# A decoder block's feed-forward stage with tokens on partitions, weights as the moving operand, and the second low-rank matrix inside the down product

## The chip, the core and the metric

The kernel runs on one core of a Trainium2 chip. The metric is device time in microseconds (us), the median of several executions. The engines are TensorE (PE in the profile; its weight loads are PEld), VectorE (DVE), ScalarE (ACT), GpSimd (POOL) and SyncE (SP), which here only issues DMAs. Each engine runs its own list of instructions in order and waits on semaphores for the others.

## What is computed

A pre-norm decoder block on x of shape 8 x 128 x 512 in float32: a masked mixing layer with GELU, a cross attention with 32 query and 8 key heads, and a feed-forward layer, each added to x after a layer norm. The change touches only the last:

```python
def _qlora_linear(x, wq, A, B):
    w = jnp.tile(wq, (1, 4))
    return x @ w.T + (x @ A.T @ B.T) * 0.5
gate = silu(_qlora_linear(x, w1q, a1, b1))      # 512 -> 1376, rank 2
up = _qlora_linear(x, w3q, a3, b3)              # 512 -> 1376, rank 2
x = x + _qlora_linear(gate * up, w2q, a2, b2)   # 1376 -> 512, rank 2
```

Because each weight is a tile repeated four times, the kernel first adds the four 128-wide quarters of x and multiplies the sum by the 128 x 1376 core of a weight, and it adds the four 344-wide quarters of gate * up before the down product. The low-rank sums (gate * up) @ a2.T need all 1376 columns.

## The kernel before, in words

Every large product is made of three products of float32r numbers: high times high, low times high, high times low, where the low part is what is left of a float32 after its rounding (helper `three`, lines 263 to 265). Splitting a value takes one ACT copy (high) and one DVE or POOL subtraction (low).

The feed-forward stage has two halves of 512 tokens. `up` (PE) makes a tile of hidden units by tokens: the stationary operand is a block of 128 (or 88) columns of a weight, `g1_h`, `g1_l`, `g3_h`, `g3_l`, and the moving operand is the 512 tokens of `xs_h`, `xs_l`. A half has UPS = 12 such tiles (three row groups of 128, 128 and 88 by four quarters), so there are 24 calls of 8 matmuls of 512 columns: three for each of the two weights and two that add the low-rank part (line 660). ACT takes the silu (`silu`, line 984), DVE multiplies (`gate_up`, line 1316), POOL adds the quarters into `gsum` (line 1571). For the second low-rank product DVE weighs each tile with a column of `a2c` and adds it up in a PSUM bank for each rank (`weigh`, lines 1329 and 1333); ACT and POOL take a share of it aside. `lora_out` then sums over the hidden units by two float32 matmuls with a selecting matrix in each half (lines 668, 670). `down_rows` and `down_lora` make 8 blocks of 128 tokens of the result, 9 matmuls and one low-rank matmul (line 693) each, and DVE adds x (`add_out`, line 1362).

The order on each engine is that in which the code issues: a loop over the 24 tiles with `down_rows` put between them on PE, and DVE, ACT and POOL loops to match. DVE runs `gate_up(i)` before `weigh(i - 1)`. PE's loop waits for `gated` of two tiles back.

The stage's weights are loaded by SP while the last eight slots of the attention run (a slot is one block of 128 tokens for one key head): in lines 445 to 449 once the last attention projections are done, and in lines 452 to 455 the down weights `g2_raw` and `bd_raw`. ACT rounds the down weights in `down_hi`, in slot 64, between norm work and `norm_c(5)` and ahead of the last copy `o_h` (line 934) of the attention. That copy feeds the subtraction `o_l` on DVE (line 1234) and then the last output product of the attention on PE.

## Time and profile before

| | us |
|---|---|
| median of 3 runs | 707.75 (707.51 to 708.44) |
| the profiled execution's own time | 709.52 |
| its span, first to last instruction | 707.7 |
| first matmul of `up` | 631.96 after the span's start |
| last matmul of the kernel begins | 704.03 |

All times inside the kernel below are us after the span's start. A row of instructions gives start, duration, engine, line, operation, operands; a bracket at its end tells how long the engine was idle before it and what ended that. The start-to-start distance of neighbouring rows is the rate at which an engine takes instructions, which for PE, DVE and ACT is shorter than the duration, since neighbours overlap.

### The profile page before, as it was taken

What the parts mean: (1) busy time and instruction counts of PE and PEld (TensorE: products, weight loads), DVE (VectorE), ACT (ScalarE), POOL (GpSimd) and SP (SyncE); (2) the same over time, 40 slices, a digit from 0 to 9 for tenths busy, and PEclk for the clock granted to TensorE, in tenths of its full rate; (3) what the DMA queues carried; (4) which work ended last, traced back from release to release, by engine and by line L of the source; (5) the groups of instructions that cost most, each with busy time, mean ns of one, the idle gap of its engine ahead of it and who ended that gap; (6) DMA issues with size and microseconds to landing.
All of it is one profiled execution on the core that took longest, in us unless ns stands there. A gap on an engine that the chain in (4) does not pass through costs nothing.

```text
span 707.7 us, 11825 instructions
## 1 busy us (share of the span) xinstructions
PE 700.2 (99%) x3634; PEld 585.0 (83%) x3634; DVE 482.8 (68%) x1294; ACT 320.9 (45%) x941; POOL 353.3 (50%) x304
## 2 busy tenths in 40 slices
PE   9999999999999999999999999999999999999998
PEld 7788888888888888888888888888888888866775
DVE  5978676566666665666657656676656668769966
ACT  5875534443433343434344434343434346865432
POOL 1599743363654442636443425364524345648543
PEclk9999999999999999999999999999999999999999
DMA  8433311011211010102110101111101015000011
GB/s 303 141 90 104 90 31 31 16 45 30 75 45 31 18 31 26 45 30 60 45 45 16 30 30 45 30 45 45 61 16 31 1 41 164 0 1 1 0 60 60
DMA packets 19775, 35.51 MB, mean 50 GB/s; under 512 B 2651, under 2 KB 3931, under 8 KB 19731
## 3 DMA queue, kind: packets, MB, share of 16 engines
q1 hardware_dynamic: 19731, 35.01, 16.2%
q8 instruction: 17, 0.28, 0.2%
q14 instruction: 27, 0.22, 0.1%
HBM read 32.91 MB, written 2.10 MB: 49 GB/s over the span
## 4 chain that ended last, share of the span: by engine, by line
PE 93%; DVE 3%; POOL 2%; ACT 1%; issue 1%; DMA 0%; DVEq 0%; SPq 0%; ACTq 0%
PE ps L263 26%; PE ps L265 26%; PE ps L264 26%; PE ps L583 7%; PE ps L594 4%; PE ps L660 2%; PE ps L636 1%; POOL xres L1426 1%; POOL rstd L1420 1%; PE ps L570 1%; DVE o_l L1234 1%; ACT pr L950 0%; PE ps L489 0%; DVE xT_l L1089 0%; DMA stg<-in_stream 0%
## 5 line engine op out<-in xcount | busy, mean ns | idle before, releaser
L1491 POOL TENSOR_TENSOR pr<-pr,rc 128x512 f32<-128x512 f32 x64 | 66.7, 1042 | 277.3 <-DVE rc L1274 277.3
L897 ACT CAST pT_h<-ps 128x512 fp32r<-128x512 f32 x64 | 37.6, 587 | 241.0 <-PE ps L594 241.0
L1222 DVE TENSOR_TENSOR pT_l<-ps,pT_h 128x512 fp32r<-128x512 f32 x64 | 44.3, 692 | 101.1 <-ACT pT_h L897 101.1
L263 PE MATMUL ps<-wo_h,o_h 128*128 128x512 f32 x256 | 106.0, 414 | 1.5 <-DVE o_l L1234 1.2
L1431 POOL TENSOR_TENSOR qr<-qr,rot 128x512 f32<-128x512 f32 x80 | 102.5, 1289 | 3.8 <-DVE rot L1166 3.7
L263 PE MATMUL ps<-xT_h,wq_h 128*128 128x512 f32 x256 | 104.1, 406 | 0.0
L950 ACT ACTIVATE pr<-pr,nmx 128x128 f32<-128x128 f32 x256 | 100.0, 395 | 2.9 <-DVE nmx L1253 2.8
L265 PE MATMUL ps<-wo_h,o_l 128*128 128x512 f32 x256 | 100.4, 392 | 0.0
L264 PE MATMUL ps<-wo_l,o_h 128*128 128x512 f32 x256 | 100.2, 391 | 0.0
L265 PE MATMUL ps<-xT_h,wq_l 128*128 128x512 f32 x256 | 100.1, 391 | 0.0
L264 PE MATMUL ps<-xT_l,wq_h 128*128 128x512 f32 x256 | 99.7, 389 | 0.0
L583 PEld LDWEIGHTS ps<-qr 128*128 128x128 f32 x512 | 66.9, 191 | 5.2
L1161 DVE TENSOR_TENSOR qr<-ps,cst 128x512 f32<-128x512 f32 x80 | 55.3, 691 | 17.8 <-PE ps L265 15.8
L583 PE MATMUL ps<-qr 128*128 128x128 f32 x512 | 67.4, 274 | 0.0
L1253 DVE CUSTOM_DVE_ANT_0 pr<-ps,maskq 128x128 f32<-128x128 f32 x256 | 58.6, 285 | 0.0
L263 PEld LDWEIGHTS ps<-wo_h,o_h 128*128 128x128 f32 x256 | 48.2, 188 | 11.7 <-DVE o_l L1234 2.9
L265 PEld LDWEIGHTS ps<-wo_h,o_l 128*128 128x128 f32 x256 | 48.1, 188 | 10.6
L265 PEld LDWEIGHTS ps<-xT_h,wq_l 128*128 128x128 f32 x256 | 48.0, 188 | 10.4
L1164 DVE TENSOR_TENSOR rot<-ps,cst 64x512 f32<-64x512 f32 x80 | 55.4, 693 | 1.1
L1166 DVE TENSOR_TENSOR rot<-ps,cst 64x512 f32<-64x512 f32 x80 | 54.7, 684 | 1.1
L264 PEld LDWEIGHTS ps<-wo_l,o_h 128*128 128x128 f32 x256 | 48.3, 189 | 8.6 <-issue 0.2
L264 PEld LDWEIGHTS ps<-xT_l,wq_h 128*128 128x128 f32 x256 | 48.3, 189 | 8.5
(156 smaller groups left out, 1522.8 us busy)
## 6 DMA issues: line engine op xcount, KB each, us to landing
stg<-in_stream SPq DMA_DIRECT2D x92, 256.0 KB, 2.6
xres<-in_x SPq DMA_DIRECT2D x8, 256.0 KB, 8.7
out<-ost SPq DMA_DIRECT2D x7, 256.0 KB, 2.1
first_w<-in_stream SPq DMA_DIRECT2D x4, 256.0 KB, 5.7
spm<-in_spmask SPq DMA_DIRECT2D x1, 1024.0 KB, 8.6
g_raw<-in_w1q SPq DMA_DIRECT2D x1, 688.0 KB, 3.7
g_raw<-in_w3q SPq DMA_DIRECT2D x1, 688.0 KB, 4.0
bg_raw<-in_bg_rows SPq DMA_DIRECT2D x1, 516.0 KB, 6.2
```

The source lines that it names most:

```text
L263: pe.matmul(dst, a_hi, b_hi, start=first, stop=False)
L264: pe.matmul(dst, a_hi, b_lo, start=False, stop=False)
L265: return pe.matmul(dst, a_lo, b_hi, start=False, stop=last)
L583: mm = pe.matmul(scores[:, n % 2, h, :], qr[:, n // 4 % 2, 1 + h, cols], qr[:, n // 4 % 2, 0, cols], start=True, stop=True)
L950: last = act.activation(pr[:, n % 2, h, :], pr[:, n % 2, h, :], ACT.Exp, bias=nmx[:, n % 2, h:h + 1], scale=-1.0, accum_out=rs[:, n % 2, h ...
L1161: dve.tensor_tensor(qr[:, half % 2, e, :].rearrange("p (b s) -> p b s", b=4), src, table(0, DK, cosT), ALU.mult)
L1164: dve.tensor_tensor(dst[0:h], src[h:DK], table(h, DK, sinT), ALU.mult)
L1166: dve.tensor_tensor(dst[h:DK], src[0:h], table(0, h, sinT), ALU.mult).then_inc(rope_mul, 1)
L1222: dve.tensor_tensor(pT_l[:], ps[:, 4, :], f(pT_h[:]), ALU.subtract).then_inc(pT_lod, 1)
L1253: last = dve.tensor_tensor_reduce(pr[:, n % 2, h, :], scores[:, n % 2, h, :], maskq[:, b, :], -1.0, HIGHEST, ALU.add, ALU.min, nmx[:, n % ...
L1431: pool.tensor_tensor(qr[:, half % 2, e, :], qr[:, half % 2, e, :], rot[:, t % 2, :], ALU.add)\
L1491: pool.tensor_tensor(pr[:, n % 2], pr[:, n % 2], rc[:, n % 2, :].rearrange("p (h a) -> p h a", a=1) .to_broadcast([P, HG, P]), ALU.mult).t ...
```

## The change

The product is turned around. `up(s)` has 32 steps, four quarters by eight blocks of 128 tokens: the tokens (`xs_h`, `xs_l`, `u_s`) are stationary, and 344 columns of the weights move. A result has tokens on partitions and 344 hidden units along the row. The two PSUM results sit in banks s % 2 and 2 + s % 3. `gate_up` multiplies inside the PSUM bank; ACT copies the product out (`copy_gate`), to `gsum` for the first quarter and to `gate` for the others, and POOL adds. The low-rank sums now run along a row: DVE's `weigh` makes, for each rank, one `tensor_tensor_reduce` of the PSUM product with a row of a2, which must be present on all 128 partitions (`a2_first`, `a2_second`). `sum_parts` adds the four partial sums into columns 344 and 345 of `gsum`. PE then transposes the 3 x 128 columns of `gsum` (`transpose_g`), ACT and DVE split the result (`split_g`), and `down_all` makes the down product with nine matmuls: the two low-rank rows are rows 88 and 89 of the last group, and b2 lies beside w2 in `g2_raw`. `lora_out`, `down_lora`, `lsec`, `lora` and ACT's and POOL's share in weighing go. In the diff FQ is 344, FT 3, EXT 90.

```diff
+        a2_first = sb(r1, "a2_first", [P, FF])
...
+        a2_second = sb(r2, "a2_second", [P, FF])
...
-            sp.dma_start(a2c[:], a2_cols).then_inc(in_ff[3], 16)
+            for r, row in enumerate((a2_first, a2_second)):
+                for i in range(FT * 4):
+                    at_row = i % 4 * FQ + i // 4 * P
+                    rows = min(P, FQ - i // 4 * P)
+                    sp.dma_start(row[0:1, at_row:at_row + rows], a2_cols[0:rows, i, r:r + 1].rearrange("p o -> o p"),
+                                 allow_slow_non_contiguous=True).then_inc(in_ff[3], 16)
+            sp.wait_ge(in_ff[3], RANK * FT * 64)
+            for k in range(7):
+                if k:
+                    sp.wait_ge(in_a2, RANK * 16 * k)
+                for row in (a2_first, a2_second):
+                    sp.dma_start(row[1 << k:2 << k, :], row[0:1 << k, :]).then_inc(in_a2, 16)
...
-            sp.dma_start(bd_raw[:], b2_rows).then_inc(in_ff[2], 16)
+            sp.dma_start(g2_raw[FQ - (FT - 1) * P:EXT, FT - 1, :], b2_rows[0:RANK]).then_inc(in_ff[2], 16)
...
-                    pe.wait_ge(gated, i - 1)
-                halves = ((0, g1_h, g1_l, bg_s, bg_lod), (1, g3_h, g3_l, bu_s, bu_lod))
-                for s, w_h, w_l, _, _ in halves:
-                    three(pe, ps[0:rows, 2 * s + i % 2, :], w_h[:, cols], w_l[:, cols], xs_h[:, toks],
-                          xs_l[:, toks], True, False)
...
+                if s >= 2:
+                    pe.wait_ge(sild, s - 1)
+                first, second = ps[:, s % 2, 0:FQ], ps[:, 2 + s % 3, 0:FQ]
+                three(pe, first, xs_h[:, toks], xs_l[:, toks], g1_h[:, cols], g1_l[:, cols], True, False)
+                if s >= 3:
+                    pe.wait_ge(weighed, s - 2)
+                    pe.wait_ge(copied, s - 2)
+                three(pe, second, xs_h[:, toks], xs_l[:, toks], g3_h[:, cols], g3_l[:, cols], True, False)
...
+                pe.matmul(first, u_s[:, toks], bg_s[:, cols], start=False, stop=True)
+                pe.matmul(second, u_s[:, toks], bu_s[:, cols], start=False, stop=True).then_inc(gu, 1)
+
+            def transpose_g(b):
...
+                pe.wait_ge(gsd, 3 * (b + 1))
+                pe.wait_ge(vd, b + 1)
+                if b >= 1:
+                    pe.wait_ge(gs_lod, b)
+                for t in range(FT):
+                    cols = slice(t * P, (t + 1) * P)
+                    mm = pe.transpose(ps[:, 5, cols], gsum[:, b % 2, cols], ident)
+                mm.then_inc(gtr, 1)
...
+            def down_all(b):
+
+                if b == 0:
+                    pe.wait_ge(g2_lo, FT)
+                elif b < B - 1:
+                    pe.wait_ge(outd, b)
+                pe.wait_ge(gs_hid, b + 1)
+                dst = ps[:, out_bank[b], :]
+                for t in range(FT):
+                    hi = gs_h[0:rows_of(t), b % 2, t * P:(t + 1) * P]
+                    pe.matmul(dst, hi, g2_h[0:rows_of(t), t, :], start=(t == 0), stop=False)
+                    pe.matmul(dst, hi, g2_l[0:rows_of(t), t, :], start=False, stop=False)
+                pe.wait_ge(gs_lod, b + 1)
+                for t in range(FT):
+                    mm = pe.matmul(dst, gs_l[0:rows_of(t), b % 2, t * P:(t + 1) * P],
+                                   g2_h[0:rows_of(t), t, :], start=False, stop=(t == FT - 1))
+                mm.then_inc(down, 1)
...
+            for s in range(STEPS):
+                b, j = s // 4, s % 4
+                up(s)
...
+                if b >= 1 and j == 1:
+                    transpose_g(b - 1)
+                if b >= 1 and j == 3:
+                    down_all(b - 1)
+            transpose_g(B - 1)
+            down_all(B - 1)
...
+            def copy_gate(s):
+
+                b, j = s // 4, s % 4
+                act.wait_ge(gated, s + 1)
...
+                act.copy(dst, ps[:, 2 + s % 3, 0:FQ]).then_inc(copied, 1)
+
+            def split_g(b):
+                act.wait_ge(gtr, b + 1)
+                if b >= 2:
+                    act.wait_ge(down, b - 1)
...
+                act.copy(gs_h[:, b % 2, :], ps[:, 5, 0:FT * P]).then_inc(gs_hid, 1)
...
+            def gate_up(s):
+                dve.wait_ge(sild, s + 1)
+                second = ps[:, 2 + s % 3, 0:FQ]
+                dve.tensor_tensor(second, second, sil[:, s % 2, :], ALU.mult).then_inc(gated, 1)
+
+            def weigh(s):
+
+                b, j = s // 4, s % 4
+                dve.wait_ge(copied, s + 1)
+                if s:
+                    dve.wait_ge(weighed, s)
+                for r, row in enumerate((a2_first, a2_second)):
+                    last = dve.tensor_tensor_reduce(prod[:, r, :], ps[:, 2 + s % 3, 0:FQ],
+                                                    row[:, j * FQ:(j + 1) * FQ], LORA_SCALE, 0.0, ALU.mult,
+                                                    ALU.add, vpart[:, b % 2, r, j:j + 1])
+                last.then_inc(weighed, 1)
...
+                dve.tensor_reduce(gsum[:, b % 2, FQ:FQ + RANK], vpart[:, b % 2], AX.X, ALU.add).then_inc(vd, 1)
...
+            dve.wait_ge(in_a2, RANK * 16 * 7)
+            dve.wait_ge(in_ff[3], RANK * FT * 64)
+            for s in range(STEPS):
+                b, j = s // 4, s % 4
+                gate_up(s)
+                if s:
+                    weigh(s - 1)
+                if b >= 1 and j == 0:
+                    sum_parts(b - 1)
+                if b >= 2 and j == 1:
+                    add_out(b - 2)
+                if b >= 1 and j == 2:
+                    split_g(b - 1)
```

POOL's loop adds the quarters of each step with j > 0, with no other work in it. ACT's `down_hi` has two copies where it had three.

SP, the loads behind the attention. Before, lines 448 to 454:

```order
L448 DMA bu_raw<-in_bu_rows 96x1376
L449 DMA a2c<-in_a_cols 128x24
L452 DMA g_raw<-in_w2q 128x2x512 [waits womm]
L454 DMA g_raw<-in_w2q 88x512
```

After, the same place (in_a_cols is the a2 table in HBM here; a_first and a_second are the new rows of a2):

```order
L430 DMA bu_raw<-in_bu_rows 96x1376
L435 DMA a_first<-in_a_cols 1x128x1 x8
L435 DMA a_first<-in_a_cols 1x88x1 x4
L435 DMA a_second<-in_a_cols 1x128x1 x8
L435 DMA a_second<-in_a_cols 1x88x1 x4
L442 DMA a_first<-a_first 1x16x86 [waits in_ff3]
L442 DMA a_second<-a_second 1x16x86
L442 DMA a_first<-a_first 2x1376 [waits in_a2]
...
L442 DMA a_first<-a_first 64x1376 [waits in_a2]
L442 DMA a_second<-a_second 64x1376
L445 DMA g_raw<-in_w2q 128x2x512 [waits womm]
```

The load of one small table has become 24 gathers and seven rounds of two copies, each round waiting for the one before, and the down weights' load stands behind them.

PE, in the second half. Before, from the end of one `up` over `lora_out` to the next:

```order
L660 MATMUL ps<-u_s,bg_s 128x512
L660 MATMUL ps<-u_s,bu_s 128x512
L668 MATMUL ps<-lora,cst 96x512 [waits l_first]
L670 MATMUL ps<-lora,cst 96x512 [waits l_second]
L263 MATMUL ps<-xs_h,g_h 128x512 [waits gated]
L264 MATMUL ps<-xs_l,g_h 128x512
L265 MATMUL ps<-xs_h,g_l 128x512
L263 MATMUL ps<-xs_h,g_h 128x512
```

After, the end of `up(4b+1)`, `transpose_g(b-1)` and the head of `up(4b+2)`:

```order
L657 MATMUL ps<-bg_s,u_s 128x344
L658 MATMUL ps<-bu_s,u_s 128x344
L669 MATMUL ps<-cst,gsum 128x128 [waits gs_lod,vd,gsd]
L669 MATMUL ps<-cst,gsum 128x128 x2
L261 MATMUL ps<-g_h,xs_h 128x344 [waits sild]
L262 MATMUL ps<-g_l,xs_h 128x344
L263 MATMUL ps<-g_h,xs_l 128x344
L261 MATMUL ps<-g_h,xs_h 128x344 [waits copied,weighed]
```

The two products of `lora_out` have gone, and in each block PE comes to a transposition that waits for DVE's vd, POOL's gsd and DVE's gs_lod.

DVE, around the same place. Before:

```order
L1316 TENSOR_TENSOR gate<-ps,sil 128x512 [waits gsd,l_dve,sild]
L1333 SCALAR_TENSOR_TENSOR ps<-gate,a2c,ps 128x512 [waits l_dve,gated]
L1316 TENSOR_TENSOR gate<-ps,sil 128x512 [waits gsd,prodd,l_dve,sild]
L1333 SCALAR_TENSOR_TENSOR ps<-gate,a2c,ps 128x512 [waits l_dve,gated]
L1333 SCALAR_TENSOR_TENSOR ps<-gate,a2c,ps 128x512 [waits l_dve]
L1316 TENSOR_TENSOR gsum<-ps,sil 128x512 [waits l_dve,gs_lod,sild]
```

After, steps 4b and 4b+1 (ISA is the `tensor_tensor_reduce`, then the read of its sum):

```order
L1247 TENSOR_TENSOR ps<-ps,sil 128x344 [waits sild]
L1256 ISA prod,vpart<-ps,a_first 128x344 [waits weighed,copied]
L1256 ISA vpart 128x1
L1256 ISA prod,vpart<-ps,a_second 128x344
L1256 ISA vpart 128x1
L1265 TENSOR_REDUCE gsum<-vpart 128x2 [waits gtr,weighed]
L1247 TENSOR_TENSOR ps<-ps,sil 128x344 [waits sild]
L1256 ISA prod,vpart<-ps,a_first 128x344 [waits weighed,copied]
L1256 ISA vpart 128x1
L1256 ISA prod,vpart<-ps,a_second 128x344
```

`sum_parts`, which gives vd, stands behind `gate_up(4b)` and the two reductions of step 4b - 1.

## Rows read from the trace of the kernel before

**Rows 1.** The page's chain of work that ended last, by engine.

```profile
PE 93%; DVE 3%; POOL 2%; ACT 1%; issue 1%; DMA 0%; DVEq 0%; SPq 0%; ACTq 0%
```

**Rows 2.** PE's timeline: start, duration, line; of value products, then the feed-forward stage.

```profile
567.79 0.28 PE L263 MATMUL ps<-wv_h,cT_h 128*128 128x256 f32 x1
...
569.22 0.40 PE L263 MATMUL ps<-pT_h,ve_h 128*128 128x512 f32 x1
...
631.96 0.40 PE L263 MATMUL ps<-xs_h,g_h 128*128 128x512 f32 x1
...
681.79 0.40 PE L263 MATMUL ps<-xs_h,g_h 128*128 128x512 f32 x1
...
693.04 0.40 PE L263 MATMUL ps<-g_h,gs_h 128*128 128x512 f32 x1
...
698.49 1.02 PE L668 MATMUL ps<-lora,cst 128*96 128x512 f32 x2
...
704.03 0.39 PE L693 MATMUL ps<-bd_s,v_s 96*128 96x512 f32 x1
```

**Rows 3.** The chain in order of time: start, us on it, what.

```profile
639.99 0.44 PE ps L570 x4
...
698.65 0.86 PE ps L668 x2
```

**Rows 4.** Groups by line and shape: count, busy us, mean ns, idle before.

```profile
L968 ACT CAST ve_h<-ps 128x128 fp32r<-128x128 f32 x32 | 8.5, 266 | 44.2 <-PE ps L265 44.2
...
L1253 DVE CUSTOM_DVE_ANT_0 pr<-ps,maskq 128x128 f32<-128x128 f32 x256 | 58.6, 285 | 0.0
...
L1274 DVE RECIPROCAL rc<-rs 128x4 f32<-128x4 f32 x64 | 11.4, 178 | 53.1 <-ACT pr L950 52.9
...
L1571 POOL TENSOR_TENSOR gsum<-gsum,gate 128x512 f32<-128x512 f32 x12 | 16.2, 1349 | 16.4 <-DVE ps L1333 6.3 <-DVE gate L1316 5.6 <-DVE ps L1329 3.7
```

**Rows 5.** DVE's timeline in an attention slot.

```profile
610.52 0.28 DVE L1253 CUSTOM_DVE_ANT_0 pr<-ps,maskq 128x128 f32<-128x128 f32 x1
...
611.36 0.69 DVE L1222 TENSOR_TENSOR pT_l<-ps,pT_h 128x512 fp32r<-128x512 f32 x1
611.96 0.68 DVE L1067 BATCH_NORM_STATS2 stats<-xres 128x6 f32<-128x512 f32 x1
```

**Rows 6.** Handing over from PE to ACT to DVE: their timelines at the first tiles.

```profile
634.07 0.60 ACT L984 ACTIVATE sil<-ps 128x512 f32<-128x512 f32 x1 [1.05 <-PE ps L660]
634.77 0.69 DVE L1316 TENSOR_TENSOR gsum<-ps,sil 128x512 f32<-128x512 f32 x1 [0.72 <-ACT sil L984]
...
635.44 0.39 PE L660 MATMUL ps<-u_s,bu_s 96*128 96x512 f32 x1
...
635.87 0.60 ACT L984 ACTIVATE sil<-ps 128x512 f32<-128x512 f32 x1 [1.20 <-PE ps L660]
636.50 0.69 DVE L1316 TENSOR_TENSOR gate<-ps,sil 128x512 f32<-128x512 f32 x1 [1.04 <-ACT sil L984]
```

**Rows 7.** Timelines at the end of the attention: ACT's down weights, ACT's last o_h, PE's last product.

```profile
622.91 1.04 ACT L921 CAST g_h<-g_raw 128x1024 fp32r<-128x1024 f32 x1
...
625.96 0.59 ACT L934 CAST o_h<-ps 128x512 fp32r<-128x512 f32 x1
...
628.79 0.79 PE L263 MATMUL ps<-wo_h,o_h 128*128 128x512 f32 x1
```

**Rows 8.** SP's timeline, two issues that follow each other.

```profile
590.62 0.44 SPq L449 DMA_DIRECT2D a2c<-in_a_cols  x1
591.11 0.49 SPq L452 DMA_DIRECT2D g_raw<-in_w2q  x1
```

**Rows 9.** The page's DMA issues: count, KB each, median us from issue to landing.

```profile
stg<-in_stream SPq DMA_DIRECT2D x92, 256.0 KB, 2.6
...
out<-ost SPq DMA_DIRECT2D x7, 256.0 KB, 2.1
...
g_raw<-in_w1q SPq DMA_DIRECT2D x1, 688.0 KB, 3.7
```

More of the change, by code:

```diff
@@ L372, in out_cols, with rows_of @@
             return [slice(p * D // parts, (p + 1) * D // parts) for p in range(parts)]
-        def up_of(i):
-            t = i % UPS // 4
-            return i // UPS, t, i % 4, min(P, FQ - t * P)
-        def alone(i):
-            return i % 2 == 0 or i % UPS == UPS - 1
-        def weighed(i):
-            return sum(2 if alone(j) else 1 for j in range(i + 1))
-        def aside(i):
-            return sum(not alone(j) for j in range(i + 1))
-        def added(i):
-            return sum(not alone(j) and j % UPS != 1 for j in range(i + 1))
+        def rows_of(t):
+            return P if t < FT - 1 else EXT
         loop_slots = range(FIRST, FIRST + BODY)
@@ L689, in down_lora, with up @@
[L689 to L694 removed]
+            def up(s):
+                b, j = s // 4, s % 4
+                cols = slice(j * FQ, (j + 1) * FQ)
+                toks = slice(b * S, (b + 1) * S)
+                if s == 0:
+                    pe.wait_ge(g_lo, 4)
+                if b % 4 == 0 and j == 0:
+                    pe.wait_ge(xs_lod, b // 4 + 1)
+                if s >= 2:
[6 more added lines that the diff above has]
+                three(pe, second, xs_h[:, toks], xs_l[:, toks], g3_h[:, cols], g3_l[:, cols], True, False)
+                if b % 4 == 0 and j == 0:
+                    pe.wait_ge(u_lod, b // 4 + 1)
+                if s == 0:
+                    pe.wait_ge(bg_lod, 1)
+                    pe.wait_ge(bu_lod, 1)
+                pe.matmul(first, u_s[:, toks], bg_s[:, cols], start=False, stop=True)
+                pe.matmul(second, u_s[:, toks], bu_s[:, cols], start=False, stop=True).then_inc(gu, 1)
@@ L944, in slot @@
                     norm_c(B - 4)
-                    for i in range(3):
+                    for i in range(2):
                         down_hi(i)
@@ L1014, in split_v, with silu @@
-            def split_v(hf):
-                act.wait_ge(vm, hf + 1)
-                if hf == 1:
-                    act.wait_ge(down, 4)
-                act.mul(v_s[:], ps[0:STK, v_bank[hf], :], LORA_SCALE).then_inc(v3_hi, 1)
+                act.mul(u_s[:, cols], ps[0:STK, u_bank[hf], :], LORA_SCALE).then_inc(u_hid, 1)
+            def silu(s):
+                act.wait_ge(gu, s + 1)
+                if s >= 2:
+                    act.wait_ge(gated, s - 1)
+                act.activation(sil[:, s % 2, :], ps[:, s % 2, 0:FQ], ACT.Silu).then_inc(sild, 1)
@@ L1357, in add_out, with sum_parts, split_g @@
+            def sum_parts(b):
+                dve.wait_ge(weighed, 4 * b + 4)
+                if b >= 2:
+                    dve.wait_ge(gtr, b - 1)
+                dve.tensor_reduce(gsum[:, b % 2, FQ:FQ + RANK], vpart[:, b % 2], AX.X, ALU.add).then_inc(vd, 1)
+            def split_g(b):
+                dve.wait_ge(gs_hid, b + 1)
+                dve.tensor_tensor(gs_l[:, b % 2, :], ps[:, 5, 0:FT * P], f(gs_h[:, b % 2, :]), ALU.subtract)\
+                   .then_inc(gs_lod, 1)
             def add_out(b):
```

333 lines of the change are left out of this document (71 added, 262 removed).

## The prediction, made before the changed kernel was run

> **What bounds the kernel now.** I read the chain that ended last first: PE holds 93% of it [rows 1], so this is a kernel of matmuls placed end to end, and time goes or comes where PE does less or waits. Next I read PE's timeline of the feed-forward stage [rows 2]: it begins at 631.96 and its last matmul at 704.03. With one slot of 0.23 us for that last one the stretch is 72.3 us. From 681.79 to 693.04 six calls of `up`, 48 matmuls, take 11.25 us, 0.234 each. From 693.04 to 698.49 there are 24 down matmuls, 0.227 each. The float32 products of the low-rank parts are the dear ones: 0.86 us on the chain for one of 512 columns, and 0.44 for four transpositions, 0.11 each [rows 3]. The work of the stretch is then 192 x 0.234 = 45.0 (`up`), 80 x 0.227 = 18.2 (down with its low-rank matmul), 4 x 0.86 = 3.4 (`lora_out`), four such products again in `lora_in(1)` = 3.4, and three `transpose_c` at 0.44 = 1.3, in all 71.3. So PE waits for only 1.0 us of 72.3: the other engines are hidden, and the question for the change is whether they stay so.
>
> **PE's own work.** The nearest row to a matmul of 344 columns is the run of 12 with 256 columns between 567.79 and 569.22 [rows 2], 0.119 us each, every one with its own weight load. Between that and 0.234 at 512, 344 columns give 0.159 (bounds 0.119 and 0.234; I take the value in between since both ends lie on a line with the column count). There are 32 x 8 = 256 of them: 40.7 us, against 45.0, a gain of 4.3, which is the part of the third row group that was only 88 of 128 wide. Down falls from 80 to 72 matmuls: -1.8. `lora_out` goes: -3.4. `transpose_g` adds 24 transpositions at 0.11: +2.6. `lora_in` and `transpose_c` are as before. Sum -6.9, and if the old 1.0 of waits is also gone, PE could do the stretch in 64.4 us. All of this lies on the path.
>
> **The wait that is put in.** In each block PE runs `up(4b)`, `up(4b+1)`, and then `transpose_g(b-1)`, which needs `sum_parts(b-1)` of DVE. That stands behind `gate_up(4b)` in DVE's list, though it needs nothing from it, and `gate_up(4b)` needs PE's `up(4b)`. I count from the slot in which PE's `up(4b)` ends. The last product is complete 0.16 later (a duration of 0.39 to 0.40 against a slot of 0.234 [rows 2]). A handover from one engine to the next is 0.04 (635.83 to 635.87), 0.03 (636.47 to 636.50) and 0.10 (634.67 to 634.77) [rows 6]; I take 0.065. Silu on ACT: 0.266 at 128 columns [rows 4] and 0.60 at 512 [rows 6] give 0.45 at 344. DVE takes four 128-wide reductions with their reads in 0.84, 0.21 each, and a 512-wide operation in 0.60 [rows 5], so 0.43 at 344; the last one's result comes after its duration, 0.285 at 128 [rows 4] and 0.69 at 512 [rows 6], so 0.51. Step by step: silu starts at 0.225 and ends at 0.68; `gate_up` starts at 0.745; the two reductions of step 4b - 1 start at 1.175 and 1.605, the second ends at 2.115; `sum_parts` from 2.18, and with the 0.178 of the smallest DVE operation shown [rows 4] ends at 2.36; PE may go at 2.42. PE is there after one `up`, 8 x 0.159 = 1.27. It waits **1.15 us in each block**, with all that is queued behind it: the next two steps and the down product. POOL's sum is not the last to arrive: ACT's copy ends near 1.05, and 1.349 us at 512 columns [rows 4] give 0.91 at 344, so it is done near 2.0; it would decide from 1.25 us on.
>
> For the five middle blocks (b - 1 = 2 to 6) that is 5.75. In block 0 it is 0.75, as a short wait of `up(5)` for the three PSUM banks (0.6) comes first. Block 1 has `lora_in(1)` ahead of it, 3.4 us of PE work, and waits for nothing; but its down product waits 1.1 for ACT, which has `split_sum(1)` ahead of `split_g(1)`. For the other down products `split_g` is 0.16 late each (five, 0.8). At the end nothing is left to cover: the last transposition waits for the whole chain with both reductions of two steps, 1.6, and the last down product for ACT's copy, 0.75. In all 0.6 + 0.75 + 5.75 + 1.1 + 0.8 + 1.6 + 0.75 = 11.35. The stretch becomes 64.4 + 11.35 = 75.75, **3.4 us longer** than 72.3. With handovers of 0.04 throughout it is 2.6, with 0.10 it is 5.0. What follows the last matmul is as before.
>
> ACT's and DVE's lists are otherwise not full: a block costs DVE 4 x (0.43 + 0.86) + 0.18 + 0.60 + 0.47 = 6.4 us, of the 7.5 that PE's work in it takes. That the low-rank sums no longer use POOL and ACT costs nothing, as neither ended the chain.
>
> **The loads.** SP has 24 gathers and 14 copies ahead of the down weights. Issues follow each other by 0.49 [rows 8], so gathers start from 590.62 to 601.9. A DMA lands 1.95 after its issue apart from its bytes for loads (2.6 at 256 KB and 3.7 at 688 KB, 2.55 us for a MB), and 1.45 for stores from SBUF (2.1 less 0.65) [rows 9]. So the last gather lands at 603.4 to 603.9 if small pieces cost nothing more; no row shows pieces of 4 bytes, the upper end is 24 gathers one after another, 24 x 1.95 = 47 us, and I take 605, near the lower end, since the a2 table's own load of 128 small rows took only 0.44 to issue. A round is a handover, 0.49 for the second copy, and 1.45 to 1.95 plus bytes: 2.0 to 2.7, five of them 12, the sixth (352 KB) 2.75. The seventh starts at 619.8 and is not waited for by SP. The down weights are issued about 1 later, behind 0.7 MB of copies and with 0.7 MB of their own, 3.6 us of bytes: they land at about 626 (bounds 622 and 631 without slow gathers). ACT wants them at 622.91 [rows 7]. With them landing at L, ACT's two copies take 1.5, the norm 1.07, so `o_h` starts at L + 2.6 and not at 625.96; DVE's subtraction and PE's product follow 0.62 and 0.75 later, at L + 4.0. PE is free at 628.79 [rows 7]. The loss is L - 624.9: **1.1 us** at 626, nothing up to 624.9, 6 at 631.
>
> The Trainium skill, page DMA: Bandwidth & Descriptors, section Rules for kernel authors, says that a strided last dimension lowers to one descriptor per element. By that each gather is up to 128 pieces where a row of the trace has 128 small pieces in one issue. The time would be unchanged if pieces are cheap; if they are not, it is the third rival below. No row of this trace shows their price.
>
> **Sum.** +3.4 + 1.1 = +4.5. On the profiled execution's own 709.52 this is 714.0; on the median 707.75 it is 712.3, and I forecast that.
>
> **Rivals.** *The waits don't come, faster.* If DVE's chain is 1.15 us shorter than I put it, by quicker 344-wide reductions and handovers, PE finds vd there; the seven waits before transpositions but the last go (6.5), `up(5)` has no more wait (0.6): 68.65 against 72.3, -3.7. With 0 to 1.1 for the loads: 704.1 to 705.2. Against it: two operations of 344 columns and a silu can't end in 1.27 us by any row here. For it: PE's waits of the trace before were 1.0 in all, and the new form of low-rank sum is one nobody has timed here. Chance 0.13. A stretch between this and the forecast, within 0.2% (1.4 us, about what a measurement of this kernel can tell from no change): 0.09.
>
> *DVE's reductions are dearer.* They read two sources of which one is PSUM, 344 wide, and are followed by a read of the sum. The four of rows 5 hid it; if at 344 it takes 0.2 more for each, the wait in a block becomes 1.55 and a block costs DVE 8.0 us, over PE's 7.5. That adds 8 x 0.4 to 0.5: about 716. Chance 0.10.
>
> *The gathers are slow.* From L = 632 on PE loses 7 us or more in one piece at the end of the attention: 718.3 and up; each us of a gather's delay is one us of the kernel. Against it: small rows of a2 landed beside 2 MB of other loads. At the far bound (47 us) it would be near 748. Chance 0.12.
>
> The forecast itself, 709.5 to 717, has 0.56.
>
> **Range.** It reaches into the fast rival (half of it) and to the beginning of the slow gathers: 704.8 to 719.5, with some 0.17 left out. Faster 0.13; same 0.09; slower 0.56 + 0.10 + 0.12 = 0.78.
>
> **What would show it.** PE's rows in a block: slots of 0.159 for 344 columns; a wait before each first transposition of 1.0 to 1.3 that ends with DVE's small reduction; none before block 1's. PE's busy work in the stage down by 7. ACT idle before the first copy of the down weights, ended by a DMA, for 3 us. I am wrong if the transpositions don't wait, if POOL's sum ends their wait, if the matmuls at 344 take 0.19 or more, or if the down weights land before 624.9 or after 631.

## The result, and the profile after

| | median | executions | ratio to before |
|---|---|---|---|
| before | 707.70 us | 707.51 to 708.44 (4) | |
| after | 729.27 us | 728.3 to 729.37 (4) | 1.0297 [1.0282, 1.0312] |

The change makes the kernel 3.0% slower. The prediction had 712.3 with a range up to 719.5: the sign was right, the size was not, and what happened is its third rival, to which it gave 0.12.

The page of the kernel after (span 727.5, that execution's own time 729.33): busy time of PE, the clock that it was granted in 40 slices of 18.2 us, and the chain that ended last, by engine and by line.

```profile
PE 696.1 (96%) x3706; PEld 591.3 (81%) x3706; DVE 482.1 (66%) x1398; ACT 322.2 (44%) x968; POOL 339.3 (47%) x302
...
PE   8999999999999999999999999999999999478886
...
PEclk9999999999999999999999999999999999879999
...
PE 83%; SPq 5%; DMA 4%; POOL 2%; issue 2%; DVE 2%; ACT 1%; POOLq 0%; DVEq 0%; ACTq 0%
```

PE's share of the chain is 83% and no longer 93% [rows 1]. SP's issuing and DMAs, which had no share to speak of, hold 9%. PE's busy row has a hole in the 35th slice (618 to 637), and the clock is below full in that slice and in the next. SP's timeline of that stretch, start and duration of each issue:

```profile
588.53 8.66 SPq L435 DMA_DIRECT2D a_first<-in_a_cols  x12
597.24 11.07 SPq L435 DMA_DIRECT2D a_second<-in_a_cols  x12
609.71 0.59 SPq L442 DMA_DIRECT2D a_first<-a_first  x1
...
612.17 0.70 SPq L442 DMA_DIRECT2D a_first<-a_first  x1
...
628.49 0.51 SPq L442 DMA_DIRECT2D a_first<-a_first  x1
...
629.68 1.04 SPq L445 DMA_DIRECT2D g_raw<-in_w2q  x1
...
632.51 0.27 SPq L448 DMA_DIRECT2D g_raw<-in_b_rows  x1
```

The 24 gathers take 8.66 and 11.07 us to issue, 0.72 and 0.92 each, against the 0.49 of [rows 8]. Then seven rounds, which start at 609.71, 612.17, 614.93, 618.22, 621.82, 625.19 and 628.49. Only behind them are the down weights issued. ACT's first copy of them starts at 636.50, after 15.6 us of waiting for the DMA of `in_b_rows`. PE's timeline there:

```profile
623.63 3.60 PE L631 MATMUL ps<-xc,a_raw 128*96 128x512 f32 x8
640.36 0.79 PE L261 MATMUL ps<-wo_h,o_h 128*128 128x512 f32 x1 [13.13 <-DVE o_l L1178]
640.95 0.63 PE L262 MATMUL ps<-wo_l,o_h 128*128 128x512 f32 x1
...
645.64 0.49 PE L261 MATMUL ps<-g_h,xs_h 128*128 128x344 f32 x1
...
646.18 0.32 PE L263 MATMUL ps<-g_h,xs_l 128*128 128x344 f32 x1
646.34 0.32 PE L261 MATMUL ps<-g_h,xs_h 128*128 128x344 f32 x1
```

The last attention product starts at 640.36 in place of 628.79 [rows 7]. Its first matmuls follow each other by 0.43 us for 512 columns and not by 0.23: half clock, 1.2 GHz, up to about 646. From 640.36 to the stage's first matmul it is 5.28 us, where it was 3.17 before (628.79 to 631.96).

PE's waits from 600 us on: in total, times, longest.

```profile
PE ps L261 <- DVE o_l L1178: 14.0, 3, 13.1
PE ps L669 <- POOL gsum L1463: 6.1, 6, 1.4
PE ps L682 <- ACT gs_h L973: 1.6, 2, 1.1
PE ps L563 <- DVE xs_f L1173: 1.3, 1, 1.3
PE ps L669 <- DVE gsum L1265: 1.0, 1, 1.0
```

In the stage, PE waits 10.0 in ten pieces (the last four rows); shorter gaps aren't in this list. It lasts from 645.64 to 724.14 (the last three matmuls start at 723.44 and take 0.23 each): 78.5 us against 72.3 [rows 2].

**The sum.** Before's profiled execution was 2.1 us late from its start on (SP's issue of `in_w3q` is at 588.75 there and at 586.66 here), so marks of before count 2.1 less. The last attention product is then 13.7 late (640.36 + 2.1 - 628.79), the half clock behind it costs 2.1 (5.28 - 3.17), and the stage 6.2 (78.5 - 72.3). Together 22.0, less 2.1 for before's late start is 19.9, and the two profiled executions lie 19.8 apart (729.33 - 709.52).

### The profile page after: what moved, and what is told of

Its sections match the earlier page's. It is cut to its first block, busy times and chain, and to the rows that moved or that the text cites. A ratio compares the mean times of both kernels' runs of the same rounds, so it can differ in the third digit from the quotient of the medians.

```text
span 727.5 us, 12169 instructions
## 1 busy us (share of the span) xinstructions
PE 696.1 (96%) x3706; PEld 591.3 (81%) x3706; DVE 482.1 (66%) x1398; ACT 322.2 (44%) x968; POOL 339.3 (47%) x302
## 2 busy tenths in 40 slices
DMA packets 23061, 36.74 MB, mean 51 GB/s; under 512 B 5777, under 2 KB 7057, under 8 KB 23015
## 4 chain that ended last, share of the span: by engine, by line
PE 83%; SPq 5%; DMA 4%; POOL 2%; issue 2%; DVE 2%; ACT 1%; POOLq 0%; DVEq 0%; ACTq 0%
PE ps L261 23%; PE ps L263 23%; PE ps L262 23%; PE ps L576 7%; PE ps L587 3%; SPq L435 2%; DMA a_second<-a_second 2%; DMA spm<-in_spmask 1%; PE ps L682 1%; POOL gsum L1463 1%; POOL xres L1333 1%; PE ps L686 1%; PE ps L683 1%; SPq L442 1%; PE ps L669 1%
## 5 line engine op out<-in xcount | busy, mean ns | idle before, releaser
L1178 DVE TENSOR_TENSOR o_l<-ps,o_h 128x512 fp32r<-128x512 f32 x64 | 44.0, 687 | 30.8 <-ACT o_h L902 19.6
```

## The experiments

Kernels that were measured together share their runs of before; ratios are to those, with 95% intervals. "The chain" below is the 24 gathers and the seven rounds.

### Where 16 us at the end of the attention come from

**1. The chain in the kernel before.** The gathers and rounds of the changed kernel stand ahead of the down weights' loads of the kernel before, into rows that nobody reads.

```
+            for r, row in enumerate((a2_first, a2_second)):
+                for i in range(FT * 4): ... sp.dma_start(row[0:1, at_row:at_row + rows], ...)
+            sp.wait_ge(in_row, RANK * FT * 64)
+            for k in range(7): ... sp.dma_start(row[1 << k:2 << k, :], row[0:1 << k, :])
```

> The kernel before with nothing changed but that SP also issues the 24 gathers and the seven rounds of copies, to rows that nobody reads, behind the load of a2c and ahead of the down weights. Theory D: this part alone costs what it costs in the changed kernel, 13.7 of PE standing and about 2.1 of the low clock, 723.5. Rival F: 707.7, since the old stage is unchanged.

Measured: 724.77 (724.5 to 725.03) against 708.69, ratio 1.0222 [1.0204, 1.0241], +16.1. The waits of ACT and PE, and the window from 620 to 640 (busy time of PE, its weight loads, DVE, ACT and POOL; the last columns are the clock, the DMA share and GB/s):

```profile
ACT g_h L937 <- DMA bd_raw<-in_b_rows: 16.3, 1, 16.3
PE ps L266 <- DVE o_l L1250: 15.2, 3, 14.3
```

```profile
620.00:640.00 20.00, 7.58 (x27) 4.43 (x27) 3.37 (x8) 3.69 (x8) 2.86 (x2) 0.75 0.50 112
```

No instruction of the turned stage is in this kernel, and it loses 16.1 of the changed kernel's 21.6. So three quarters of the loss are SP's queue, and the fallen clock comes with it.

**2. One load per row.** Each row of `a2` is loaded from HBM into all 128 partitions by one DMA; gathers and rounds are gone, and the stage is the changed one.

```
-                for i in range(FT * 4): ... (24 gathers)
-            for k in range(7): ... (14 copies)
+                sp.dma_start(row[:], a2_cols[r:r + 1, :].to_broadcast([P, FF])).then_inc(in_ff[3], 16)
```

> The changed kernel with each row of a2 brought to all 128 partitions by one load that reads the same 5504 bytes of HBM 128 times, from a2 in its own layout, in place of gathers and rounds. Theory D: 713.5 (729.3 less 15.8), the down weights land before ACT wants them, and what is left above 707.7 is the stage's own 6.2 us of waits less 0.4. Rival F: 725 or more. Rival H (128 reads of one place in HBM are slow): the load takes over 20 us, and DVE or ACT waits for it, 720 or more.

Measured: 714.27 (714.16 to 715.66), ratio 1.0082 [1.0061, 1.0102]. SP's timeline:

```profile
589.43 0.44 SPq L431 DMA_DIRECT2D a_first<-in_a_cols  x1
589.92 0.49 SPq L431 DMA_DIRECT2D a_second<-in_a_cols  x1
590.45 0.43 SPq L434 DMA_DIRECT2D g_raw<-in_w2q  x1
```

A row of 5.4 KB from HBM, repeated into 128 partitions, issues as quickly as a plain load, and the down weights' loads stand 39 us earlier in the queue. ACT's copy of them no longer waits, PE's 13.1 is gone, the clock is 1.00 throughout. What is left, 5.6 us over before, is the stage.

**3. The rounds kept, the gathers not.** One contiguous load per row, and the seven rounds.

```
-                for i in range(FT * 4): ... (24 gathers)
+                sp.dma_start(row[0:1, :], a2_cols[r:r + 1, :]).then_inc(in_ff[3], 16)
```

> The changed kernel with one contiguous load for each row of a2 in place of the 24 gathers; the seven rounds of copies are kept. It splits the 12.5 us by which the down weights were later than I put them: gathers 6.8, rounds 4.0, last load 1.7. Theory D: the chain ends some 18 us earlier, the down weights land near 618 to 620, before ACT wants them: 713.5. If the rounds were the dear part (over 25 us), it would stay above 718. Rival F: 725 or more.

Measured: 717.3 (713.44 to 719.29), ratio 1.0111 [1.0069, 1.0152], the widest spread of all.

```profile
597.49 0.60 SPq L438 DMA_DIRECT2D a_first<-a_first  x1
...
618.68 0.51 SPq L438 DMA_DIRECT2D a_first<-a_first  x1
...
622.71 0.27 SPq L444 DMA_DIRECT2D g_raw<-in_b_rows  x1
```

The two small rows are issued at 590.01 and 590.46, and the first round starts 7.0 us later: they land beside some 2 MB of other loads. (The trace of before had the like: `a2c`, 12 KB, landed 7.3 us after its issue.) The rounds then take 21.2 to the seventh. ACT waits 4.3 us for the down weights and PE 1.8 in one piece for what comes of it. With plain loads in place of the gathers the chain lasts 29.9 us (590.01 to 619.88) where it was 41.2 (588.53 to 629.68). I had expected it some 18 us shorter, and 713.5; it is 11.3 shorter, and theory D's number wasn't reached. The rounds are its larger part, and without any gather they are still enough to make the down weights late.

**4. The down weights' loads first.** The three loads of the down weights are put ahead of the gathers; nothing else changes.

```
+            sp.dma_start(g2_raw[:, 0:FT - 1, :], ...)   # and two more, moved up
             for r, row in enumerate((a2_first, a2_second)):
                 for i in range(FT * 4): ...
-            sp.dma_start(g2_raw[:, 0:FT - 1, :], ...)
```

> The changed kernel with the loads of the down weights issued ahead of the 24 gathers and seven rounds of copies; nothing else differs. Theory D (the queue of SP: the down weights land 12.5 us later than I put them, PE then stands still for 13 us and works at the low clock afterwards): the whole 15.8 us go, 13.7 of standing and 2.1 of clock, from 729.3 to 713.5, plus up to 1.5 because DVE's first multiplication now waits for the last round, which lands near 633 us after the span's start: 713.5 to 715, granted clock 1.00 throughout, no idle time of ACT before its first copy of the down weights. Rival F (the turned stage itself costs the 21 us by its waits and its clock, the late weights only take up slack): 725 or more. Rival G (the gathers' late end is just moved on to DVE's first multiplication): 719 or more.

Measured: 719.03 (716.67 to 719.44), ratio 1.0134 [1.0108, 1.016], 4.8 more than with one load per row. The wait before the last product is gone, and another has come behind the first steps: waits of DVE and of PE.

```profile
DVE ps L1247 <- DMA a_second<-a_second: 3.0, 1, 3.0
...
PE ps L261 <- DVE vpart L1256: 2.3, 1, 2.3
```

The last round was issued at 632.45 and its data are wanted at the first weighing: this is rival G, at its 719. In the profiled executions the stage is 3.8 longer than kernel 2's (631.87 to 713.95, 82.1 against 78.3). Some 2.0 of that are waits: 2.3 more here, 0.4 less for `xs_f`. Another 1.7 is half clock: the last down product's nine matmuls take 3.9 (710.06 to 713.95) in place of 2.2. The rest of the 4.8 is a later start of the profiled execution, 1.1 (`in_w3q` is issued at 588.68 and at 587.56 in kernel 2). So the order of the queue alone isn't a remedy: with the chain in it, one of two readers is late.

**5. Useless products in the hole.** The changed kernel, with 15 float32 products of 128x512 where PE waits.

```
                 if n == SLOTS:
                     lora_in(0)
+                    for i in range(15):
+                        pe.matmul(ps[:, 0, :], ident, maskq[:, 0:4, :]..., start=True, stop=True)
```

> The changed kernel as it is (729.3), with 15 products of 128x512 columns of no use (a constant by a mask, into a free bank) put where TensorE idles for 13.1 us until the loads behind the gathers have landed. Nothing else changes, the loads land when they did. In the changed kernel the granted clock fell in that stretch (0.81 and 0.85 in two windows of 20 us) and the first 5.5 us of products behind it ran at 0.427 us per 512 columns. Theory C (the idle time also costs the clock, some 2.1 us): with the engine kept busy the clock stays at 1.00 and the time falls by 2.1, to 727.2, ratio 1.0268. Rival: the clock isn't what these products were slow for (operands, a cold array): no change, 729.3, and 0.427 still stands behind the wait. If the useless products outlast the wait, up to 0.5 is added.

Measured: 728.59 (726.87 to 730.24), ratio 1.028 [1.0258, 1.0302]. PE's timeline:

```profile
627.53 13.04 PE L701 MATMUL ps<-maskq,cst 128*128 128x512 f32 x30
641.27 0.50 PE L261 MATMUL ps<-wo_h,o_h 128*128 128x512 f32 x1 [0.70 <-DVE o_l L1181]
...
644.13 0.33 PE L261 MATMUL ps<-g_h,xs_h 128*128 128x344 f32 x1
```

The mechanism is as theory C has it: with PE at work through the hole, the product behind it runs at full clock, 2.86 us to the stage's first matmul in place of 5.28. The time fell by 0.7 only, inside the interval of both kernels, where theory C had 2.1: the clock behind the gap is shown by the rows, the gain in time is not. Two things stand against the gain of 2.4 in this execution: the loads landed 0.9 later (ACT's copy at 637.4 after 636.5, 0.4 of it a later start), and its stage took 79.3 in place of 78.5, as its last products ran at half clock. PE's window from 722 to 727 of this kernel:

```profile
722.00:727.00 5.00, 1.59 (x4) 0.68 (x3) 0.76 (x2) 0.00 (x0) 0.00 (x0) 0.50 0.15 52
```

The same window of the changed kernel has a clock of 1.00, with the same waits ahead of it (1.39 and 0.57). Why it fell in one and not in the other isn't settled here.

### What the turned stage itself costs

The base of these is kernel 2 (ratio 1.0082). Its waits in the stage are those of the changed kernel to 0.1 us, its stage lasts from 630.75 to 709.08, 78.3.

**6. Rank 0's weighing on 8 columns.** The weighing for the first of two ranks covers 8 of 344 columns; the rest of that low-rank sum is left out.

```
+                    n = FQ if r else 8
-                    last = dve.tensor_tensor_reduce(prod[:, r, :], ps[:, 2 + s % 3, 0:FQ],
+                    last = dve.tensor_tensor_reduce(prod[:, r, 0:n], ps[:, 2 + s % 3, 0:n],
```

> The kernel with one load per row (714.3), but VectorE's weighing for rank 0 covers 8 columns of the 344 in each step; the rest of that low-rank sum is left out. It takes some 0.4 us of VectorE's 0.51 away in each step and touches nothing of GpSimd's additions. It tells who ends the wait before the transposition: the profile names GpSimd's addition, while by the ends of the two, VectorE's small sum of partial sums is last, by 0.2 to 0.3. Theory V (VectorE last): each of seven waits falls by 0.2 to 0.3 until GpSimd's addition is last in its place, and at the two last ones by as much: 712.2 to 713, ratio 1.0055. Rival G (GpSimd last, as the profile names it): 714.3, no change. Rival K (VectorE is the bound of the whole stage): 0.4 in each of 29 steps, 11 off, 703 to 706.

Measured: 711.15 (710.6 to 713.44), ratio 1.0039 [1.0024, 1.0055], 3.0 less than its base by the ratios. One of the transpositions' waits, as PE's timeline has it; in the base the same one, at 663.24, waits 0.94:

```profile
664.02 0.55 PE L658 MATMUL ps<-cst,gsum 128*128 128x128 f32 x3 [0.61 <-POOL gsum L1452]
```

VectorE was last, though the profile names GpSimd: with some 0.4 us taken from VectorE, and GpSimd's addition where it was (it starts 0.04 before PE's last slot in both), this wait is 0.33 shorter. The seven before transpositions together fall from 7.1 to 4.3, more than the 0.2 to 0.3 each that I had expected, and then it is GpSimd's turn. A wait for two semaphores is put down to one of them, and this row named the wrong one.

**7. The sums transposed one step later.** `transpose_g(b-1)` behind `up(4b+2)`, the down product of a block behind `up(4b+8)`.

```
-                if b >= 1 and j == 1:
+                if b >= 1 and j == 2:
                     transpose_g(b - 1)
-                if b >= 1 and j == 3:
-                    down_all(b - 1)
+                if b >= 2 and j == 0:
+                    down_all(b - 2)
```

> This is the kernel that loads each row of the second low-rank matrix with one load (714.3, ratio to before 1.0082), with one edit: the sums of block b-1 are transposed one step later, after the gate and up products of step 4b+2 instead of 4b+1, and the down product of block b-1 is put back in the same way, to after step 4b+4. In that kernel's trace TensorE waits 1.0 before the transposition of block 0 and 0.94 before each of the next ones (4.7 in five or six), and two waits before the down product hold 1.6 together. Theory W (the rest of the loss stands in waits for the sums, placed too close behind the work that makes them): with 1.87 us more of products ahead of each transposition the waits of 1.0 and of 0.94 go, 5.7 in all, and the two waits of 1.4 and 0.6 behind the last block stay: 714.3 - 5.7 = 708.6, ratio 1.000 (0.998 to 1.003). Rival K (VectorE and not TensorE is the bound of this stage, the waits are only where it shows): VectorE is busy 6.6 to 7.3 of each 9.0 us there, so that it has no slack of its own; the wait comes back before the up products, as banks that are not yet read, and the time stays at 713 to 715.

Measured: 710.87 (710.01 to 712.43), ratio 1.0032 [1.0021, 1.0043]. PE's waits in it:

```profile
PE ps L671 <- ACT gs_h L963: 2.5, 3, 1.4
PE ps L260 <- DVE vpart L1246: 1.6, 5, 0.4
PE ps L552 <- DVE xs_f L1163: 1.3, 1, 1.3
```

All seven waits before transpositions are gone (7.1 us). 3.5 of that is in the time: 1.6 comes back in five waits for a PSUM bank that VectorE has not yet weighed, and 1.5 in down products (2.5 and another 0.6 for `gs_l`, where it was 1.6). Theory W holds for where the loss was, though not with its 708.6, and K for a part: VectorE's list is close enough to PE's to show next.

**8. Weighing and copy ahead of product and silu.**

```
-                gate_up(s)
                 if s:
                     weigh(s - 1)
+                gate_up(s)          # and copy_gate(s - 1) ahead of silu(s) on ScalarE
```

> Again the kernel with one load per row (714.3), with the order of two operations of a step exchanged on ScalarE and VectorE: the weighing of the gated values of step s-1 goes ahead of the product gate x up of step s on VectorE, and ScalarE's copy of step s-1 ahead of its silu of step s. Nothing is left out. Theory W: the last step of a block then has its sums one operation earlier: silu 0.46 on ScalarE and the product 0.52 on VectorE are no longer between the up product and the weighing, so the wait before a transposition (0.94 to 1.4, seven of them) falls by 0.3 to 0.5 each: 711 to 712.5. Rival: the chain product, copy, weigh, product of two engines (0.52 + 0.44 + twice 0.51, and three or four handovers, about 2.2) becomes longer than a step's 1.87 us on TensorE, 29 steps then cost 0.1 to 0.35 each: 717 to 724.

Measured: 710.41 (709.53 to 713.02), ratio 1.0025 [1.0014, 1.0036], 4.1 less than its base and more than I expected of it. The waits before transpositions shrink from 7.1 to 2.7 in two pieces; those before down products grow from 1.6 to 2.6 in seven. A block without a large wait takes 7.91 us (from one transposition at 671.32 to the next at 679.23), where the changed kernel's take 8.92, so the longer loop of two engines is not a bound. (This trace is of the slowest of twelve executions, 713.02: behind a wait of 1.91 for the last transposition it ran at half clock, while nine of the twelve were granted 0.999 or 1.000.)

**9 and 10. The orders together.** Both have kernel 7's placement, the split of the sums ahead of a step's silu and product, and two transpositions of normalised rows one step later; kernel 9 has also kernel 8's order.

```
-                if s in (1, 3, 6):
-                    transpose_c(B - 3 + (1, 3, 6).index(s))
+                if s in (1, 4, 7):
+                    transpose_c(B - 3 + (1, 4, 7).index(s))
```

> All reorderings together on the kernel with one load per row, nothing left out. Transposition of the sums one step later (alone: ratio 1.0032), weighing and copy ahead of product and silu (alone: 1.0025), and two new ones: the split of the transposed sums on ScalarE and VectorE goes ahead of the step's silu and product, and two of the normalised rows' transpositions go one step later, since TensorE waits 1.3 to 1.4 before the second of them in every kernel so far. Theory W (the rest of the loss is waits put in by where the operations stand): of the kernel with the weighing ahead, 710.4, the waits of 1.4 (transposition), 1.9 (last block's sums), 0.8 and 0.7, 0.6, 0.4 (blocks 2 to 5) go, 5.8, and a wait of 0.6 to 1.4 stays at each of the two last down products: 705 to 706.5, ratio 0.995 to 0.997, under the kernel before. Rival (VectorE's chain of product, copy, weighing sets the period of a step): it took 1.91 per step there in blocks 3 and 4 against TensorE's 1.87 to 1.98 with the block's share of the down product, so that waits that go come back elsewhere: 708.5 to 710.

> The same kernel, but with the product ahead of the weighing on VectorE and silu ahead of the copy on ScalarE, as in the changed kernel. Beside the kernel with the transposition of the sums one step later alone (ratio 1.0032, 710.9) it has the earlier split and the later transposition of normalised rows. Theory W: of that kernel's waits 1.34 (transposition), 1.36 (the down product of the last block but one) and 0.6 (two waits before down products) go: 707.6, ratio 0.9985; the five waits of 0.2 to 0.35 for banks that VectorE has not read, 1.6 in all, stay, and with them 1 to 1.6 of difference to the kernel with everything. Rival: the later split of the normalised rows only moves the wait of 1.34 to another step: 709 to 710.

Measured: kernel 9 712.0 (710.62 to 715.15), ratio 1.0043 [1.003, 1.0056]; kernel 10 708.96 (707.17 to 711.6), ratio 1.0007 [0.9993, 1.0021]. For kernel 9 I was wrong by 5.5 us: its waits before transpositions are gone, but its end is worse. PE's timeline, from the slowest of its six executions (715.15; the others 710.62 to 712.17):

```profile
701.81 0.47 PE L671 MATMUL ps<-g_h,gs_h 128*128 128x512 f32 x1 [1.84 <-ACT gs_h L963]
...
703.65 1.49 PE L675 MATMUL ps<-g_h,gs_l 128*128 128x512 f32 x3
```

ACT has the copy of step 30 ahead of the split there, and that copy waits for VectorE; the down product of block 6 waits 1.84 for the split, and from 702.8 on all but the last matmuls follow each other by 0.43, half clock: some twelve of 512 columns, 2.4 us more. The wait of 1.84 is in the program's order; the half clock is this execution's, and no trace is kept of one at the median. So the two orders don't gain together what they gain apart, and why the median is even 1.3 above kernel 8's by the ratios is shown only in part. In kernel 10 the first end is better and the last transposition waits instead:

```profile
PE ps L658 <- POOL gsum L1452: 1.7, 1, 1.7
PE ps L260 <- DVE vpart L1246: 1.6, 5, 0.4
```

Its twelve executions lie apart by the clock: the five granted 1.000 took 707.17 to 708.37, the seven granted 0.994 to 0.998 took 708.22 to 711.6. The trace is of one at 1.000, and its stage lasts 72.0 (630.32 to 702.27).

**11. Two down products at the end.** Kernel 10, with block 5's down product held back to behind the last step, in its own bank, and the last third of block 6's behind the last transposition.

```
-                if b >= 2 and j == 0:
+                if 2 <= b < B - 1 and j == 0:
                     down_all(b - 2)
-            down_all(B - 2)
+            down_all(B - 3)
+            down_hi(B - 2)
             transpose_g(B - 1)
+            down_lo(B - 2)
             down_all(B - 1)
```

> The kernel with the later transposition, the earlier split and the late weighing (709.0, ratio 1.0007), with its end filled: the down product of block 5 is held back from step 28 to behind the last gate and up products, into a bank of its own, so that TensorE has 3.5 us of down products between the last step and the transposition of block 7's sums in place of 2.1, and the last third of block 6's down product (0.7) goes behind that transposition. There the transposition waited 1.67 and the last down product 0.57. Nothing is left out. In a part of that kernel's executions (710 to 711.6 against 707.2 to 708.4) and in the profile of the one with the weighing ahead, the last 10 us ran at half clock, behind just such waits. Theory W: 1.4 of the 1.67 and the 0.57 go, 1.9 in all: 705.5 for an execution at full clock, 707 for the median, ratio 0.9955 to 0.998. Rival: VectorE has block 5's sum with the residual and its store behind the last weighing now, the end is its chain and not TensorE's, and nothing is gained: 709, ratio 1.0007.

Measured: 705.35 against 707.72, ratio 0.9963 [0.995, 0.9975] (704.61 to 705.7, but for one execution of six at 1158.99 with a granted clock of 0.56, which no other kernel showed and which isn't explained). It beats both kernels, as theory W had it. All of PE's waits from 620 us on, and its last matmuls:

```profile
PE ps L260 <- DVE vpart L1254: 1.8, 6, 0.4
```

```profile
697.34 0.47 PE L670 MATMUL ps<-g_h,gs_h 128*128 128x512 f32 x1
697.65 0.40 PE L671 MATMUL ps<-g_l,gs_h 128*128 128x512 f32 x1
...
698.82 0.86 PE L677 MATMUL ps<-g_h,gs_l 128*128 128x512 f32 x3
```

The stage lasts from 629.68 to 699.52, 69.8 us: 2.1 less than kernel 10's, which are the two waits at its end (1.7 and 0.6), and 2.5 less than before's 72.3. By the ratios it gains 3.1 on kernel 10; the rest fits the clock, since all five executions were granted 0.999 or 1.000. So turning the stage around is worth 2.5 us in this kernel with all but 1.8 of the listed waits gone.

## Why the prediction missed, point by point

**The loads: this is the step that failed.** Its formula held: the loss is the landing time less 624.9, in before's frame. The landing was put at 626 and is 638.5 (636.4 here, and 2.1), so that the loss is 13.6 for 1.1. The 12.5 between them are three prices, each read from a row that was near and not like. The gathers were issued at 0.49 each by [rows 8] and cost 0.72 to 0.92: they had landed at 609.7, 6.8 later than the forecast's 605 counted in the same frame. Issuing took 8.0 more than forecast (19.7 for 24 x 0.49), and the last gather landed within 1.4 of the end of the last issue. The rounds were put at 14.8 to the seventh issue and took 18.8 (609.71 to 628.49): 4.0. The last loads, behind 0.7 MB of copies, landed 7.9 after the seventh issue and not 6.2: 1.7 (two of their issues took 1.04 and 1.70, not 0.49). What I gave as evidence against slow gathers, the table of `a2` that took 0.44 to issue, is a load of 128 rows to 128 partitions. The gather writes 128 single elements into one partition, and no row of before had that form. The one partition alone isn't dear: a contiguous row of `a2` into it took 0.41 and 0.22 to issue in kernel 3. The bounds I wrote for the gathers were 603.4 and 47 us from their start, and I took a value a twentieth of the way between them on one dissimilar row; a chance of 0.12 for the slow ones didn't follow from that. (The far bound was added up wrong, too: 32.6 later than 605 is 745, and not 748.)

The Trainium skill, page DMA: Bandwidth & Descriptors, section Rules for kernel authors, has a strided last dimension lower to one descriptor per element. The trace agrees: with the gathers the packets under 512 bytes are 5777 and without them (kernel 3) 2683, and the gathers have 2752 elements. The price came in the issue, 0.23 to 0.43 us more for each of the 24; that the number of elements sets it is argued from these rows and not tested alone.

**The clock: not foreseen at all.** PE idle for 13.1 us, then 5.28 us for what took 3.17. The prediction's rival for slow loads has no such term. The Trainium skill, page TensorE: Matmul & The Clock Gate, section Why this matters for your kernels, warns of idle gaps between bursts of matmuls, after which the clock is back at half; this gap did it, and kernel 5, which closed it, ran the same products at full clock.

**The stage: the mechanism right, the sum 2.8 short.** Forecast 75.75, measured 78.5. Timeline of all engines of the kernel after, before the down product of block 3 and at the transposition of block 4's sums:

```profile
689.74 0.50 ACT L973 CAST gs_h<-ps 128x384 fp32r<-128x384 f32 x1
...
689.97 0.32 PE L658 MATMUL ps<-bu_s,u_s 96*128 96x344 f32 x1
...
690.38 0.47 PE L682 MATMUL ps<-g_h,gs_h 128*128 128x512 f32 x1
...
694.87 0.91 POOL L1463 TENSOR_TENSOR gsum<-gsum,gate 128x344 f32<-128x344 f32 x1 [2.74 <-ACT gate L965]
694.91 0.32 PE L658 MATMUL ps<-bu_s,u_s 96*128 96x344 f32 x1
694.92 0.51 DVE L1256 CUSTOM_DVE_ANT_0 prod<-ps,a_first 128x344 f32<-128x344 f32 x1
...
695.27 0.46 ACT L951 ACTIVATE sil<-ps 128x344 f32<-128x344 f32 x1 [0.47 <-PE ps L658]
695.35 0.08 DVE L1256 DVE_READ_ACCUMULATOR2_ANT vpart<- 128x1 f32 x1
695.35 0.51 DVE L1256 CUSTOM_DVE_ANT_0 prod<-ps,a_second 128x344 f32<-128x344 f32 x1
...
695.90 0.16 DVE L1265 TENSOR_REDUCE gsum<-vpart 128x2 f32<-128x8 f32 x1
...
696.17 0.52 PE L669 MATMUL ps<-cst,gsum 128*128 128x128 f32 x3 [0.94 <-POOL gsum L1463]
```

- *The slot of 344 columns.* Forecast 0.159, measured 0.158 (646.18 to 646.34, and on). Right.
- *The pieces of the chain.* Silu 0.45 and measured 0.46, a weighing's duration 0.51 and 0.51, one after the other by 0.43 and 0.43, its read hidden, GpSimd's addition 0.91 and 0.91. Right, each from two rows with fewer and more columns.
- *The wait in a block.* Counted from the end of PE's slot it is 1.10 (694.91 + 0.16 to 696.17); forecast 1.15. GpSimd ends at 695.78 and VectorE's small sum at 696.06, so VectorE is last as forecast, which kernel 6 shows. Right, against the name in the row.
- *All waits: 1.5 short.* Each of the ten rows of idle time starts at a modelled end, 0.16 after the slot's. 10.0 + 1.6 is 11.6. The list leaves out five shorter waits: before five down products PE's row starts 0.41 after the one ahead (689.97 to 690.38) and not 0.16, and ACT's split has ended just before it (690.24). These are the five waits for `split_g` that the prediction put at 0.16 each, and they are 0.25. Together that is 12.9, forecast 11.35. The largest miss in the list is the wait of 1.34 for `xs_f`, which wasn't on it; block 0's wait came at 1.15 and not 0.75, and the 0.6 of `up(5)` didn't come.
- *PE's own work: 1.2 short.* Forecast 64.4, measured 65.6 (78.5 - 12.9). I had costed the down products at the slot of a long run. The first matmul of one takes 0.31 to the next behind a wait (697.34 to 697.65 in kernel 11), the rest 0.233 and not 0.227 (nine in 2.10, 692.67 to 694.77 there), so that nine take 2.16 in the kernel after where 2.04 were forecast: over eight blocks 0.9. Some 0.2 is the clock at the stage's start. The first product behind a transposition takes 0.24 and not 0.16, but a group of three transpositions takes 0.27 and not the forecast 0.33, which about cancels. So of the forecast gain of 6.9 in work 5.7 exist.

**The rivals.** The fast one was wrong with the changed order, and right as a mechanism: what it gave for the waits' absence, 3.7 less than before, is what kernel 11's stage comes to within 1.2 us (69.8 for 68.65). That VectorE's weighings are dearer than put was wrong, they cost 0.43. The slow gathers came, at 718.3 and up: 729.3.

## What to carry to other kernels

A queue is part of a change: count what each added DMA costs to issue, from a row of its own form, and see what is queued behind it; if no row has that form, the far bound keeps its weight. Layout by many small gathers and doubling copies is a chain with a latency at every link, and two loads that repeat a row took its place here for 0.93 us of issuing, with nothing waiting for them. And a turned stage has to be ordered anew: the sums that used to have cover got a place just behind their makers, and moving lines took 8.4 us off kernel 2 (ratio 1.0082 to 0.9963), more than the 5.7 that the arithmetic saved.

## What the runs showed that I had not expected

- A DMA of at most 128 single elements into one partition takes SP 0.72 and 0.92 us to issue, each the average of twelve (in four kernels the 24 took 19.1 to 19.7 together), a row of 5.4 KB repeated into 128 partitions 0.44 to 0.49.
- A doubling round inside SBUF takes 2.5 us with one row and 3.3 to 3.6 us from 4 rows on in the changed kernel (in kernel 3 the first took 4.1), and two rows of 5.4 KB from HBM took 7 us to land beside bulk loads on the same queue.
- The clock fell behind waits far shorter than the hole of 13.1 us: behind 1.84 us in kernel 9 it was 0.50 from 704 to 708, and behind 1.39 and 0.57 in kernel 5 it was 0.50 from 722 to 727, while the changed kernel kept 1.00 through the same two.
